# The scan's decay factors move from two SBUF buffers into three PSUM banks

## The chip, the cores and the metric

The kernel runs on one core of a Trainium2 chip. The core has five engines that work side by side and meet through semaphores: TensorE (PE, matrix products, writes PSUM only), VectorE (DVE), ScalarE (ACT), GpSimd (POOL, which reaches SBUF only) and SyncE (SP, which starts transfers here). SBUF is the working memory with 128 partitions; PSUM has eight banks of 512 fp32 numbers per partition. The metric is the device time of one execution in microseconds (us). Each engine works through its own list of instructions in order.

## The reference

Input are 64 images of 224 x 224 x 3. Everything is fp32.

```
h  = patches(x) @ W.T + b, a class token in front, + pos      # (64, 197, 192)
xs, z = split(h @ w_in.T)                                     # 384 each
xs = silu(causal depthwise conv over 4 tokens (xs))
delta_raw, B, C = split(xs @ w_xproj.T)                       # 1, 16, 16
delta = softplus(delta_raw @ w_dt.T + b_dt);  A = -exp(a_log) # A: 384 x 16
for each token t:                                             # the scan
    state = exp(delta_t * A) * state + delta_t * B_t * xs_t   # 384 x 16
    y_t = sum over n of C_t[n] * state[:, n] + d_param * xs_t
h1 = layernorm(h + (y * silu(z)) @ w_out.T)
qkv = h1 @ W_qkv.T + b + 2 * sum over the top 2 of 8 experts of p_e * B_e(A_e(h1))
out = layernorm(h1 + softmax(q k.T / 4) v @ W_proj.T + b)     # 12 heads of 16
```

## The kernel before

The 64 images are worked on in 32 pairs; a pair has T = 394 tokens (2 x 197). The 384 channels of the scan lie as three chunks of 128 partitions, so that a tile of the scan is 128 x 1182 (3 x 394). The 16 state numbers are worked on one after the other, and these 16 **steps** are the clock of the kernel: in one iteration the scan part of pair s runs its 16 steps, and between them stand pieces of the front of pair s+1 (patches, xz, conv, silu, raw, bc, the softplus), of the attention of pair s-1 and of the tail of pair s-2. The loop on the chip holds two such iterations.

For step n the scan part does this:
- ACT `decay(n)`: three ACTIVATEs with Exp write the factors exp(delta * A[n]) to `abar` (L520). Two buffers of it lie in SBUF (NA = 2). It waits until the scan that read the same buffer (scan n-2) is done. It is issued one step ahead (LEAD = 1).
- PE `b_row(n)` and `c_row(n)` (L941, L950): a matmul spreads row n of B or of C over 128 partitions into a PSUM bank. There are two banks for B and two for C (NBC = 2), so that a row waits for the reader of the row two before it. b_row runs two steps ahead.
- DVE `term(n)` (L743): state = dtx * B row. For n of 3, 5, 7 and 9, ACT instead copies the row to SBUF (`copy_b`, L533) and POOL multiplies (L437).
- DVE `scan(n)` (L756): one tensor_tensor_scan along the 1182 columns, state = abar * state + term. DVE `times_c(n)` (L749): times the C row.
- POOL `add_state(n)` (L426): yacc += state. Four state buffers (NU = 4).

After the 16 steps DVE forms y = yacc * silu(z) (L830, "yz"), PE multiplies it by w_out ("out0", "out1"), DVE and ACT normalize it ("norm"), and attention goes on: h1T, gate, spread, aw, v, k and q, 24 tiles of scores s0 to s23 whose row maxima DVE takes (L883), m (the maxima go into q), then 24 tiles t and six pv with the Exp on ACT, and r (the reciprocal of the sums). All of these use the attention banks in turn: the k-th entry of the list `uses` gets bank AB + k % NAB with NAB = 3 and waits for the last reader of that bank. The front has one bank (FB) for itself. Front work of DVE is the convolution, per chunk one L778 and three L781, and the split of B and C into bf16 parts (L788 to L796).

Which piece stands where is written out by hand in four tables, one for each engine (`pe_plan`, `act_plan`, `dve_plan`, `pool_plan`): a key n is the place in step n. In `part` of ACT, step n is copy_b(n+1) where POOL needs it, decay(n+1), the skip term at n = 1, then the pieces of n. In `part` of PE, step n is b_row(n+2), c_row(n), then the pieces of n. DVE has three places in a step: term(n+1), pieces of n, times_c(n-1), pieces of n+0.3, scan(n), pieces of n+0.6. POOL has term(n+1), add_state(n-1), pieces of n.

## Time and profile before

| | |
|---|---|
| three runs, median | 4878.76 us (4864.41 to 4884.38) |
| profiled execution, first to last instruction | 4881.9 us, inside the spread of the three; the profile has no separate time of it outside that span |
| DVE busy | 4206.5 us (86%), 4212 instructions |
| PE busy | 3539.0 us (72%), granted clock 0.850 of full speed |
| POOL busy | 3289.9 us (67%), 836 instructions |
| ACT busy | 2303.4 us (47%), 4546 instructions |
| weight loads of PE | 2561.5 us (52%) |
| first y of a pair | at 191.2 us, the 32nd at 4775.0 us |

Busy time is the time that an engine's instructions took, including what an instruction waited inside for a resource; idle time is what lies between them. A line number is a line of the kernel before; L520 stands for the ACTIVATE in `decay`, and so on. The granted clock of TensorE is a share of full speed, 2.4 GHz: 0.50 is 1.2 GHz.

### The profile page before, as it was taken

How to read it: one execution, taken by the hardware profiler on the slowest of the kernel's cores; microseconds unless marked ns; L12 is line 12 of the kernel's file. 1: busy time of each engine (PE TensorE's matmuls, PEld its weight loads, DVE VectorE, ACT ScalarE, POOL GpSimd, SP SyncE). 2: the span in 40 equal slices, each digit the busy share in tenths (PEclk: the TensorE clock that was granted, in tenths of full speed). 3: DMA queues.
4: the chain of work that ended last, by engine and by line, in shares of the span. 5: the costliest groups of instructions: out<-in, count | busy, mean ns of one | idle time of the engine just before them, and what ended most of it. 6: DMA issues, size and time to landing. Idle time of an engine off the chain costs nothing.

```text
span 4881.9 us, 59149 instructions
## 1 busy us (share of the span) xinstructions
PE 3539.0 (72%) x17344; PEld 2561.5 (52%) x17344; DVE 4206.5 (86%) x4212; ACT 2303.4 (47%) x4546; POOL 3289.9 (67%) x836
## 2 busy tenths in 40 slices
PE   4477777777777767778677777777777777777777
PEld 1255555555555555555555555555555555555555
DVE  6989888889888898888898888988888988889883
ACT  3445544545444455444454544554454545445543
POOL 4777666777667776667776677766677666767671
PEclk7788888888888889888888888888888888888888
DMA  1000000000000000000000000000000000000000
GB/s 62 10 1 13 13 13 14 13 1 13 13 14 13 1 13 13 14 13 13 1 14 13 13 14 1 14 13 13 14 11 3 13 13 14 13 1 13 3 3 6
DMA packets 22022, 56.62 MB, mean 12 GB/s; under 512 B 3292, under 2 KB 16796, under 8 KB 17564
## 3 DMA queue, kind: packets, MB, share of 16 engines
q1 hardware_dynamic: 18736, 49.80, 3.0%
q8 instruction: 183, 3.00, 0.3%
q10 hardware_dynamic: 2924, 2.35, 0.1%
q14 instruction: 179, 1.47, 0.1%
HBM read 42.47 MB, written 9.68 MB: 11 GB/s over the span
## 4 chain that ended last, share of the span: by engine, by line
DVE 36%; PE 21%; POOL 20%; issue 18%; ACT 3%; DVEq 1%; ACTq 0%; POOLq 0%; DMA 0%
POOL yacc L426 14%; DVE state L756 8%; PE PS L1087 6%; DVE state L749 5%; DVE cv L781 4%; DVE cv L778 4%; PE PS L1004 4%; DVE mpad L883 3%; POOL dt L467 3%; POOL dtx L470 3%; DVE bcrest L794 2%; DVE y L830 2%; PE PS L990 2%; DVE state L743 2%; PE PS L1063 2%
## 5 line engine op out<-in xcount | busy, mean ns | idle before, releaser
L426 POOL TENSOR_TENSOR yacc<-yacc,state 128x1182 f32<-128x1182 f32 x512 | 2083.7, 4070 | 1249.2 <-DVE state L749 1226.3
L756 DVE TENSOR_TENSOR_SCAN state<-abar,state 128x1182 f32<-128x1182 f32 x512 | 1510.0, 2949 | 0.0
L520 ACT ACTIVATE abar<-dt,negA 128x392 f32<-128x392 f32 x1536 | 839.1, 615 | 776.9 <-DVE state L756 745.6
L1087 PE MATMUL PS<-km,q 128*99 128x197 f32 x3072 | 621.0, 355 | 334.8 <-DVE mpad L883 332.9
L1110 PE MATMUL PS<-q,km 128*99 128x197 f32 x3072 | 662.9, 371 | 159.2 <-ACT o L674 114.9
L1087 PEld LDWEIGHTS PS<-km,q 128*99 128x99 f32 x3072 | 536.6, 178 | 425.9 <-DVE mpad L883 386.6
L749 DVE TENSOR_TENSOR state<-state,PS 128x1182 f32<-128x1182 f32 x512 | 704.8, 1377 | 10.3
L1110 PEld LDWEIGHTS PS<-q,km 128*99 128x99 f32 x3072 | 551.5, 186 | 256.0 <-ACT o L674 132.8
L437 POOL TENSOR_TENSOR state<-dtx,b_sb 128x1182 f32<-128x1182 f32 x128 | 486.0, 3797 | 178.7 <-ACT b_sb L533 178.7
L664 ACT ACTIVATE pT<-PS 99x394 f32<-99x394 f32 x768 | 364.5, 495 | 497.9 <-PE PS L1110 497.2
L743 DVE TENSOR_TENSOR state<-dtx,PS 128x1182 f32<-128x1182 f32 x384 | 525.4, 1369 | 81.1 <-POOL yacc L426 62.5
L883 DVE TENSOR_REDUCE mpad<-PS 99x2 f32<-99x394 f32 x768 | 400.0, 556 | 24.8 <-PE PS L1087 10.0
L941 PE MATMUL PS<-bc,sel_sb 96*128 96x394 bf16 x512 | 182.6, 367 | 217.6 <-DVE state L743 197.6
L1004 PE MATMUL PS<-wout_sb,y 128*99 128x192 f32 x768 | 199.0, 410 | 193.4 <-DVE y L830 193.4
L559 ACT ACTIVATE sz<-PS 128x394 f32<-128x394 f32 x96 | 47.9, 499 | 499.9 <-PE PS L981 499.9
L950 PE MATMUL PS<-bc,sel_sb 96*128 96x394 bf16 x512 | 187.8, 367 | 122.6 <-DVE state L749 122.6
L1004 PEld LDWEIGHTS PS<-wout_sb,y 128*99 128x99 f32 x768 | 160.4, 215 | 221.4 <-DVE y L830 180.1
L781 DVE SCALAR_TENSOR_TENSOR cv<-xpad,conv_sb,cv 128x394 f32<-128x394 f32 x288 | 250.6, 870 | 10.2
L980 PE MATMUL PS<-hT,win_sb 128*128 128x394 f32 x384 | 178.9, 550 | 58.5 <-ACT xpad L553 52.8
L941 PEld LDWEIGHTS PS<-bc,sel_sb 96*128 96x128 bf16 x512 | 54.0, 106 | 302.6 <-DVE state L743 213.1
L963 PE MATMUL PS<-xin,wpatch_sb 128*128 128x392 f32 x384 | 198.7, 688 | 12.5 <-DMA xin<-in_x_dram 12.5
L1122 PE MATMUL PS<-pT,va 99*32 99x197 f32 x3072 | 191.6, 383 | 0.5 <-ACT pT L664 0.5
(127 smaller groups left out, 5793.3 us busy)
## 6 DMA issues: line engine op xcount, KB each, us to landing
xin<-in_x_dram SPq DMA_DIRECT2D x32, 1176.0 KB, 5.9
out_dram<-pT SPq DMA_DIRECT2D x32, 148.5 KB
out_dram<-pT SPq DMA_DIRECT2D x32, 147.0 KB
win_sb<-in_w_in_dram SPq DMA_DIRECT2D x1, 768.0 KB, 6.8
wqk_sb<-in_w_qk_dram ACTq DMA_DIRECT2D x1, 768.0 KB
wpatch_sb<-in_w_patch_dram SPq DMA_DIRECT2D x1, 576.0 KB, 4.8
wout_sb<-in_w_out_dram ACTq DMA_DIRECT2D x1, 288.0 KB
wv_sb<-in_w_v_dram ACTq DMA_DIRECT2D x1, 288.0 KB
```

Source lines behind the costliest of these rows:

```text
L426: nc.gpsimd.tensor_tensor(flat(yacc), flat(yacc), flat(state[n % NU]), ALU.add).then_inc(state_summed, n_done.step(n))
L437: nc.gpsimd.tensor_tensor(state[n % NU][:], dtx[p.parity][:], b_sb[:].to_broadcast([128, DC, T]), ALU.mult).then_inc(pool_term, pu_done.st ...
L520: last = nc.scalar.activation(abar[n % NA][:, c, :, 1:], dt[b][:, c, :].rearrange("p (g t) -> p g t", g=G)[:, :, 1:], ACT.Exp, scale=negA[ ...
L664: nc.scalar.activation(pT[k % 2][:, kt, 2 * hp:2 * hp + 2, :].rearrange("p h t -> p (h t)"), PS[0:ROWS, bank(what), 0:T], ACT.Exp, scale=S ...
L743: TT(state[n % NU][:], dtx[p.parity][:], bb, ALU.mult).then_inc(input_term, u_done.step(n))
L749: TT(state[n % NU][:], state[n % NU][:], cb, ALU.mult).then_inc(c_applied, hc_done.step(n))
L756: nc.vector.tensor_tensor_scan(flat(state[n % NU]), abar[n % NA][:].rearrange("p c g t -> p (c g t)"), flat(state[n % NU]), 0.0, ALU.mult, ...
L781: STT(acc, xpad[:, c, :, j:j + LTOK], conv_sb[:, c, j:j + 1], acc, ALU.mult, ALU.add).then_inc(front_dve, f_dve.step(f"conv{c}{j}"))
L883: V.reduce_max(mpad[:, 2 * g + qt, 128 * j + MROW + i:128 * j + MROW + i + 2], PS[0:ROWS, bank(what), 0:T].rearrange("p (h t) -> p h t", h ...
L1004: MM(dst, y[:, j, cols(t)], wout_sb[:, j, :], start=(j == 0), stop=False)
L1087: last = MM(PS[0:ROWS, bank(what), i * LTOK:(i + 1) * LTOK], q[:, j, cols(2 * g + qt)], km[:, h, g * LTOK:(g + 1) * LTOK], start=True, sto ...
L1110: last = MM(PS[0:ROWS, bank(what), i * LTOK:(i + 1) * LTOK], km[:, h, cols(2 * g + kt)], q[:, h // QPC, g * LTOK:(g + 1) * LTOK], start=Tr ...
```

## The change

The three chunks of the decay factors lie side by side in PSUM banks 0 to 2 (1182 of their 1536 columns), once. decay(n) waits for scan(n-1). B has bank 3, C bank 4, attention banks 5 and 6 (NAB = 2), the front bank 7 as before. A B row or C row now waits for the reader of the row just before it. In the tables of PE and ACT most pieces get a key n + 0.5 or n + 0.6: PE does the pieces of n, then b_row(n+2) and c_row(n), then the pieces of n+0.5; ACT does copy_b(n+1), the pieces of n, decay(n+1), skip, then the pieces of n+0.6. Some score tiles move to another place on DVE and PE.

```diff
-        NA, NU = 2, 4
-        abar = [sb(f"abar{k}", [128, DC, G, LTOK]) for k in range(NA)]
+        NU = 4
...
-        BB, CB, AB, FB = 0, 2, 4, 7
-        NBC, NAB = 2, 3
+        BB, CB, AB, FB = 3, 4, 5, 7
+        NBC, NAB = 1, 2
+
+        abar = PS[:, 0:3, :].rearrange("p b t -> p (b t)")[:, 0:DC * T]
...
-        pe_plan = {0: ["patch0", "out0", "out1"], 1: ["proj", "patch1"], 2: ["h1T"],
-                   3: ["gate", "xz0", "spread"], 4: ["v", "k0", "q0", "xz1"], 5: ["k1", "q1", "xz2", "xz3"],
-                   6: score_plan[0:3] + ["xz4"] + score_plan[3:6] + ["xz5"], 7: score_plan[6:10],
-                   8: ["raw"] + score_plan[10:14], 9: score_plan[14:18] + ["bc"] + score_plan[18:24],
-                   10: ["m"] + value_plan[0:8], 11: value_plan[8:14], 12: value_plan[14:20],
-                   13: value_plan[20:26], 14: value_plan[26:28], 15: value_plan[28:30] + ["r"]}
-        act_plan = {1: ["norm"], 2: ["h1T"], 3: ["gate"], 4: ["v", "xz0", "fin", "k0", "q0", "xz1"],
-                    5: ["k1", "q1", "xz2", "xz3"], 6: ["xz4", "xz5"], 7: ["silu"], 8: ["raw"], 9: ["t000"],
-                    10: ["log"] + value_plan[1:8], 11: value_plan[8:17], 12: value_plan[17:23],
-                    13: value_plan[23:26], 14: value_plan[26:30], 15: ["r"]}
+        pe_plan = {0.5: ["patch0", "out0", "out1"], 1.5: ["proj", "patch1"], 2.5: ["h1T"],
+                   3: ["gate"], 3.5: ["spread", "xz0"], 4.5: ["v", "k0", "q0", "xz1"],
+                   5.5: ["k1", "q1", "xz2", "xz3"],
+                   6: score_plan[0:2], 6.5: score_plan[2:4] + ["xz4"] + score_plan[4:6] + ["xz5"],
+                   7: score_plan[6:9], 7.5: score_plan[9:11],
+                   8.5: ["raw"] + score_plan[11:14], 9: score_plan[14:18], 9.5: ["bc"] + score_plan[18:24],
+                   10: ["m"], 10.5: value_plan[0:8], 11.5: value_plan[8:14], 12.5: value_plan[14:20],
+                   13.5: value_plan[20:26], 14.5: value_plan[26:28], 15.5: value_plan[28:30] + ["r"]}
+        act_plan = {1.6: ["norm"], 2.6: ["h1T"], 3: ["gate"], 4: ["fin"], 4.6: ["v", "xz0", "k0", "q0", "xz1"],
+                    5.6: ["k1", "q1", "xz2", "xz3"], 6.6: ["xz4", "xz5"], 7.6: ["silu"], 8.6: ["raw"], 9.6: ["t000"],
+                    10.6: ["log"] + value_plan[1:8], 11.6: value_plan[8:17], 12.6: value_plan[17:23],
+                    13.6: value_plan[23:26], 14.6: value_plan[26:30], 15.6: ["r"]}
...
-                    6.6: score_plan[3:6], 7: score_plan[6:9], 7.3: ["s9"], 8.3: score_plan[10:12],
-                    8.6: score_plan[12:15], 9: score_plan[15:18], 9.3: score_plan[18:22],
-                    9.6: score_plan[22:24] + ["m"], 10.3: ["bc"], 11.6: ["chosen"]}
+                    6.6: score_plan[3:6], 7.3: score_plan[6:9], 7.6: score_plan[9:11],
+                    8.6: score_plan[11:15], 9.3: score_plan[15:18], 9.6: score_plan[18:24] + ["m"],
+                    10.3: ["bc"], 11.6: ["chosen"]}
...
-                if n >= NA:
-                    act.wait_ge(scanned, h_done.count(p, n - NA))
-                else:
-                    if p.has(-1):
-                        act.wait_ge(scanned, h_done.count(p.plus(-1), NST + n - NA))
+                if n >= 1:
+                    act.wait_ge(scanned, h_done.count(p, n - 1))
+                elif p.has(-1):
+                    act.wait_ge(scanned, h_done.count(p.plus(-1), NST - 1))
...
-                        abar[n % NA][:, c, :, 1:], dt[b][:, c, :].rearrange("p (g t) -> p g t", g=G)[:, :, 1:],
+                        abar[:, c * T:(c + 1) * T].rearrange("p (g t) -> p g t", g=G)[:, :, 1:], dt[b][:, c, :].rearrange("p (g t) -> p g t", g=G)[:, :, 1:],
...
                     if s and n + 1 in POOL_TERMS:
                         copy_b(s, n + 1)
+                    for w, p in works(act_plan, n, f, a, z):
+                        (front if p is f else attn)(p, w)
                     if s and n + LEAD < NST:
                         decay(s, n + LEAD)
                     if s and n == 1:
                         skip(s)
-                    for w, p in works(act_plan, n, f, a, z):
+                    for w, p in works(act_plan, n + 0.6, f, a, z):
                         (front if p is f else attn)(p, w)
...
-            for k in range(NA):
-                nc.vector.memset(abar[k][:], 0.0)
+            nc.vector.memset(abar, 0.0)
...
-                    flat(state[n % NU]), abar[n % NA][:].rearrange("p c g t -> p (c g t)"), flat(state[n % NU]),
+                    flat(state[n % NU]), abar, flat(state[n % NU]),
...
                 for n in steps:
+                    for w, p in works(pe_plan, n, f, a, z):
+                        (front if p is f else attn)(p, w)
                     if s:
                         if n + 2 < NST:
                             b_row(s, n + 2)
                         c_row(s, n)
-                    for w, p in works(pe_plan, n, f, a, z):
+                    for w, p in works(pe_plan, n + 0.5, f, a, z):
                         (front if p is f else attn)(p, w)
```

## Rows read from the trace of the kernel before

**Rows 1.** The page: the span, and busy time, share and count of each engine.

```profile
span 4881.9 us, 59149 instructions
...
PE 3539.0 (72%) x17344; PEld 2561.5 (52%) x17344; DVE 4206.5 (86%) x4212; ACT 2303.4 (47%) x4546; POOL 3289.9 (67%) x836
```

**Rows 2.** Groups by line and shape: busy us, mean ns | idle before, releasers.

```profile
L426 POOL TENSOR_TENSOR yacc<-yacc,state 128x1182 f32<-128x1182 f32 x512 | 2083.7, 4070 | 1249.2 <-DVE state L749 1226.3 <-POOL yacc L426 13.3 <-ACT yacc L542 8.5
L756 DVE TENSOR_TENSOR_SCAN state<-abar,state 128x1182 f32<-128x1182 f32 x512 | 1510.0, 2949 | 0.0
...
L743 DVE TENSOR_TENSOR state<-dtx,PS 128x1182 f32<-128x1182 f32 x384 | 525.4, 1369 | 81.1 <-POOL yacc L426 62.5 <-issue 10.7 <-POOL dtx L470 5.6
...
L883 DVE TENSOR_REDUCE mpad<-PS 99x2 f32<-99x394 f32 x768 | 400.0, 556 | 24.8 <-PE PS L1087 10.0
...
L781 DVE SCALAR_TENSOR_TENSOR cv<-xpad,conv_sb,cv 128x394 f32<-128x394 f32 x288 | 250.6, 870 | 10.2
...
L778 DVE TENSOR_SCALAR cv<-xpad,conv_sb 128x394 f32<-128x394 f32 x96 | 187.6, 1955 | 2.3 <-ACT xpad L553 2.3
...
L830 DVE TENSOR_TENSOR y<-yacc,sz 128x1182 f32<-128x1182 f32 x32 | 119.2, 3724 | 80.5 <-POOL yacc L426 80.5
```

**Rows 3.** Single lines: shortest/median/longest ns, first and last start in us.

```profile
L756 DVE TENSOR_TENSOR_SCAN state<-abar,state x512: 2586/2612/5103, 68.5 to 4766.2; 128x1182 f32<-128x1182 f32 x171
L778 DVE TENSOR_SCALAR cv<-xpad,conv_sb x96: 418/2792/2815, 25.8 to 4571.3; 128x394 f32<-128x394 f32 x96
L781 DVE SCALAR_TENSOR_TENSOR cv<-xpad,conv_sb,cv x288: 628/629/2929, 26.3 to 4573.1; 128x394 f32<-128x394 f32 x144
L792 DVE CAST bc<-bcrest x32: 359/1897/1973, 52.0 to 4610.9; 64x394 bf16<-64x394 f32 x32
L794 DVE TENSOR_TENSOR bcrest<-bcrest,bc x32: 557/4015/4019, 53.3 to 4612.8; 32x394 f32<-32x394 f32 x32
L830 DVE TENSOR_TENSOR y<-yacc,sz x32: 1359/3842/3848, 191.2 to 4775.0; 128x1182 f32<-128x1182 f32 x32
```

**Rows 4.** Timeline at the start of a pair: start us, duration us, instruction.

```profile
2412.12 2.68 POOL L426 TENSOR_TENSOR yacc<-yacc,state 128x1182 f32<-128x1182 f32 x1 [0.16 <-POOL yacc L426]
...
2413.36 3.91 DVE L756 TENSOR_TENSOR_SCAN state<-abar,state 128x1182 f32<-128x1182 f32 x1
...
2414.96 4.79 POOL L426 TENSOR_TENSOR yacc<-yacc,state 128x1182 f32<-128x1182 f32 x1 [0.16 <-POOL yacc L426]
```

**Rows 5.** Timeline of ACT, and one row of PE, in steps 4 to 8.

```profile
2456.63 0.31 ACT L641 ACTIVATE va<-PS 99x192 f32<-99x192 f32 x1
...
2458.06 0.50 ACT L553 ACTIVATE xpad<-PS 128x394 f32<-128x394 f32 x1
...
2460.97 2.95 ACT L647 ACTIVATE km<-PS,kmask_sb 128x394 f32<-128x394 f32 x6
...
2492.27 1.28 ACT L502 ACT_TABLE_LOAD   x1
2493.57 1.19 ACT L568 ACTIVATE xs<-cv 128x1182 f32<-128x1182 f32 x1
...
2494.81 2.25 PE L990 MATMUL PS<-xs,wraw_sb 128*128 128x394 f32 x6
...
2497.15 0.50 ACT L533 ACTIVATE b_sb<-PS 128x394 f32<-128x394 f32 x1
2497.54 1.64 ACT L520 ACTIVATE abar<-dt,negA 128x392 f32<-128x392 f32 x3
```

**Rows 6.** Busy time by stretch; columns: length, PE, PEld, DVE, ACT, POOL, granted clock, DMA.

```profile
2413.36:2561.85 148.49, 107.97 (x542) 78.61 (x541) 130.93 (x132) 71.84 (x142) 102.87 (x27) 0.87 0.04 11
...
2497.43:2515.70 18.27, 13.02 (x72) 10.46 (x70) 17.10 (x23) 9.06 (x15) 17.63 (x6) 1.00 0.00 1
...
2474.60:2483.80 9.20, 0.59 (x2) 0.00 (x0) 8.99 (x11) 0.50 (x1) 3.74 (x3) 0.75 0.00 0
2483.87:2488.00 4.13, 4.13 (x13) 3.70 (x14) 4.13 (x3) 0.00 (x0) 2.22 (x1) 0.50 0.02 4
```

## The prediction

> **What bounds the kernel now.** I read the page's busy shares first [rows 1]: VectorE (DVE) is busy for 4206.5 of 4881.9 us, and no other engine above 72%. The window table of one steady pair says the same: 130.9 of 148.5 us [rows 6]. So the time is DVE's queue, its work plus its waits, and each edit is priced by what it does to that queue. The groups by line [rows 2] and the spread inside them [rows 3] then show that much of DVE's "busy" is not work. A scan has a median of 2.612 us and a mean of 2.949; the first tap of the convolution (L778) takes 0.418 us at best and 1.955 on average; y (L830) 1.359 at best and 3.842 in the median. The timeline shows why [rows 4]. GpSimd's (POOL's) add at 2412.12 takes 2.68 us beside a DVE product with one operand in PSUM. The next one, at 2414.96, takes 4.79 while a scan with both operands in SBUF is running, and that scan takes 3.91. Such an instruction of DVE and one of POOL take turns, and the later one's wait is booked as its duration.
>
> **What the change gives.** With the factors in PSUM a scan has one operand in SBUF, like the product that ran beside POOL [rows 4], so I take its turns with POOL as gone. Per pair, from [rows 2, 3]: scans 16 x (2.949 - 2.612) = 5.4 us. POOL's add then takes 2.68 instead of 4.07 and is mostly over when DVE's other two-operand instructions come: L778 3 x (1.955 - 0.418) = 4.6, L781 9 x (0.870 - 0.629) = 2.2, L792 1.897 - 0.359 = 1.5, L794 4.015 - 0.557 = 3.5, y 3.842 - 1.359 = 2.5. Sum 19.7. DVE also waits for POOL's late sums before y (80.5 us) and before L743 (62.5 of its 81.1), 143.0 / 32 = 4.5 per pair. Of these 24.2 I take off 1.5: the split of the B and C rows still comes two instructions of 394 elements (0.6 each, as L781 at its shortest) behind the product that releases a POOL add of 2.68. **Gain 22.7 us per pair**; bounds 20 (y meets POOL's normalization) and 24.2.
> The scan's own duration from PSUM isn't in the trace. The bounds are 2.59 (its shortest) and 2.61 plus 0.1 (a product from PSUM, 1.369 in L743, against 1.359 from SBUF in y gives 0.01); I take 2.61. A decay stays 1.64 for its three parts [rows 5], bounds 1.5 and 1.8: no ACTIVATE that writes PSUM is in the trace.
> The Trainium skill ("ScalarE: Activation LUTs", What happens when an exp ACTIVATE runs) has ScalarE write PSUM faster than SBUF, but warns that this only helps if TensorE doesn't need most of PSUM. It names no size; a tenth off each decay would give back about 1 us per pair, and no row here shows it. The warning is the other half of this sum.
>
> **What it takes.** One buffer of factors: decay n+1 may start only when scan n has ended, not scan n-1. Between two scans DVE has 2 x 1.3 us of products, so the decay itself fits. But on ACT's queue everything in a slot n.6 now stands behind decay n+1, that is 1.64 us behind scan n's end, and before, it could run during or ahead of that scan. And with one B bank, row n+2 waits for the reader of row n+1; PE's queue behind it waits too. I walked through the 16 steps in program order with the best durations, from the start of scan 0. The waits of DVE that come up:
> - conv0 (step 4.6). From scan 4's end: decay 5 1.64, the four copies of v and the copy xz0 (2456.63 to 2458.56, 1.9 us [rows 5]) = 3.6; v's matmuls are held until the product of step 4, so up to 5.5. I take **4.5**; before, conv0 followed scan 4 at once.
> - conv2 (5.6). Decay 6 1.64, six copies of k1 2.95, q1 and xz2 0.4 each and 0.1 of latency = 5.5, against conv1's 0.42 + 3 x 0.63 = 2.3: **3.2** (2.5 to 4).
> - gate (3). h1T's two copies stand behind decay 3, then the matmuls of the gate, against one 1.3 us product on DVE: **2.6** (1 to 3).
> - res, aw (2, 3.3). proj0 now uses the bank of out0 and must wait for its normalization; spread stands behind C row 3, which waits for the product of row 2. With 1.1 off for the shorter wait of the last norm, **2.8** (0 to 5).
> - Step 8, the longest. From scan 7's end ACT does decay 8 (1.64), then silu with its two table loads up to B's copy, 2492.27 to 2497.65 = 5.4 [rows 5]: 7.1. Only then may PE make B row 10, and C row 8, raw (2.25 us [rows 5]) and the score tile s11 (four matmuls, estimated at half of 4 x 4.13 / 13 us of [rows 6], with latency 0.8) are queued behind it: 10.5. DVE has two maxima (0.5 each, L883), a product and a scan to do, 1.0 + 1.3 + 2.6 = 4.9: **5.6**, and 7.7 if PE, idle for 7 us by then, makes raw at its lower clock. After an idle stretch of this length (0.59 us busy in 9.20) PE's granted clock was 0.50, that is 1.2 GHz, and 13 matmuls filled 4.13 us; in busy stretches it is 1.00 [rows 6]. I take **6.5** (5 to 8.5).
> - Scores with two banks in place of three: DVE finds two tiles ready, not three, so each batch of three waits about 0.5, three times 1.4; and in step 9 six tiles wait for the one bc block and then come at PE's pace, another 3.6. **5** (2 to 6).
> - chosen (11.6) waits for decay 11, one ACTIVATE (1.19 as xs [rows 5]) and a pass of POOL (at least 2.68): 5.5 against DVE's 5.1; POOL's next add can take its turn first (+2.7). The decays 12 to 15 and the next pair's decay 0 stand behind softmax tiles and the last reciprocals: 0.2 to 0.8 each. Together **3** (0.5 to 6).
> - B row 1 waits for term 0 of the same pair, with term 1 behind it: **0.7**.
> Sum of the costs 4.5 + 3.2 + 2.6 + 2.8 + 6.5 + 5 + 3 + 0.7 = **28.3 us per pair**, bounds 15 and 39. The window of scan 7's end to the last maxima and q, 18.27 us now with DVE busy for 17.1 [rows 6], should be about 27 to 29.
> The Trainium skill (same page, What ACT_TABLE_LOAD costs) counts 2.66 us for a switch of tables, the drain included. The trace has a load of 1.28 us and the next ACTIVATE 0.02 after it [rows 5]; the measurement decides. By the page the step 8 chain would be 2.8 us longer, and about 85 us the whole.
>
> **Sum.** 28.3 - 22.7 = +5.6 us per pair. Between the first and the last y (191.2 to 4775.0 [rows 3]) lie 31 pairs of 147.9 us: +174. The tail of 107 us is attention alone, with two banks: +3. The first pair is scanned without attention, with the gain and few of the waits: -6. So 4881.9 + 171 = 5053 for the profiled execution. Its span is 3 us above the median of the three runs, 4878.76, and inside their spread, so I say **5050**.
>
> **Rivals.** (1) The port wins: the change is faster. The place is DVE's waits behind ACT's n.6 slots. If PE has always finished by the time ACT comes to them, conv0 costs 3.6, conv2 2.5, gate 1, res and aw nothing, the scores 2, step 8 5, the rest 3: 17 to 18, net -5: 4725. The time turns where the waits sum to 22.7. For it: 86% busy with a fifth of it being turns, surely removed. Against it: the step 8 chain and the one behind decay 5 are sums of measured work in one queue. (2) TensorE's clock: with more idle stretches, more of the matmuls that DVE waits for run at 0.50 (raw, h1T, spread, v, proj: each doubling adds 1 to 2 us), 4 us per pair more: 5170. For it: the idle stretch of [rows 6] was followed by such a piece. Against it: I have already put half of raw's doubling into step 8. (3) The two nearly cancel: within 0.5%. (4) The change doesn't do what it says: a scan with one operand in PSUM still takes turns with POOL. Then all costs and no gain, 28 x 31: some 5700; the row at 2412.12 speaks against it.
>
> **Chances and range.** The forecast 0.48 (its own range 4950 to 5130), the port wins 0.24, the clock 0.17, cancel 0.07, no relief 0.04. 0.5% is about what a measurement of this kernel tells from no change: slower by more than that 0.69, within it 0.07, faster 0.24. The range leaves out the better half of rival 1 and rival 4: 4740 to 5240.
>
> **What the profile after should show.** Scans with a mean of 2.61 and hardly a spread, POOL's L426 at a mean below 2.9, L778 near 0.45, y near 1.4: if not, rival 4. DVE's busy time some 600 us lower (near 3600) and its idle time near 1400: that is the whole argument. Waits of DVE for ACT's xpad copies before the convolution of some 7 us per pair, and before the maxima for L1087 some 8 to 11. If conv0 starts right after scan 4, or the maxima of step 8 right after scan 8, my reading of ACT's queue is wrong, and the kernel is faster. If the granted clock is well below 0.85, rival 2.

## The result and the profile after

The changed kernel takes **5442.86 us** (median of 4 runs, 5433.93 to 5447.42) against 4872.81 for the kernel before (4 runs, 4864.41 to 4884.38): a ratio of 1.1169, interval 1.1141 to 1.1197. It is 11.7% slower; forecast were 5050 us and a range up to 5240. The profiled execution grew from 4881.9 to 5445.6 us, and the time between two y from 147.9 to (5328.0 - 182.6) / 31 = 166.0 us: 18.1 more per pair, 561 of the 564 us. So it is the steady pairs that grew, not the ends.

The page of the kernel after, which answers to [rows 1]:

```profile
span 5445.6 us, 59177 instructions
...
PE 3791.7 (70%) x17344; PEld 2593.3 (48%) x17344; DVE 3821.5 (70%) x4211; ACT 2327.9 (43%) x4546; POOL 2213.3 (41%) x836
```

DVE is busy 385 us less than before and idle for 1624.1 us in place of 675.4, 949 more. 949 - 385 = 564, the growth of the span; the medians of the runs lie 570 us apart. PE does the same 17344 matmuls in 253 us more; its mean granted clock fell from 0.850 to 0.798.

Groups by line and shape (busy us, mean ns | idle before, releasers), which answer to [rows 2]; lines of this kernel are three higher on DVE, POOL and PE, two higher on ACT:

```profile
L429 POOL TENSOR_TENSOR yacc<-yacc,state 128x1182 f32<-128x1182 f32 x512 | 1375.8, 2687 | 2013.1 <-DVE state L752 1601.7 <-ACT yacc L544 404.0 <-POOL yacc L429 4.4
L759 DVE TENSOR_TENSOR_SCAN state<-PS,state 128x1182 f32<-128x1182 f32 x512 | 1336.7, 2611 | 34.9 <-ACT PS L522 34.0
L522 ACT ACTIVATE PS<-dt,negA 128x392 f32<-128x392 f32 x1536 | 823.9, 579 | 1649.8 <-DVE state L759 1620.3 <-issue 20.5 <-POOL dt L470 8.8
...
L804 DVE COPY_PREDICATED dt<-ex,dtx 128x1182 f32<-128x1182 uint32 x32 | 125.2, 3914 | 73.2 <-POOL ex L454 73.2
L826 DVE SCALAR_TENSOR_TENSOR shift<-mv,rs 99x4 f32<-99x4 f32 x64 | 73.2, 1144 | 49.6 <-ACT rs L619 30.0 <-ACT rs L605 19.5
L795 DVE CAST bc<-bcrest 64x394 bf16<-64x394 f32 x32 | 59.3, 1853 | 1.1
L833 DVE TENSOR_TENSOR y<-yacc,sz 128x1182 f32<-128x1182 f32 x32 | 46.2, 1443 | 2.9 <-POOL yacc L429 2.9
L781 DVE TENSOR_SCALAR cv<-xpad,conv_sb 128x394 f32<-128x394 f32 x96 | 45.7, 476 | 258.5 <-ACT xpad L555 258.5
...
L797 DVE TENSOR_TENSOR bcrest<-bcrest,bc 32x394 f32<-32x394 f32 x32 | 20.2, 631 | 1.1
```

Three groups of the kernel before, which [rows 2] doesn't have, for comparison with L522, L804 and L826:

```profile
L520 ACT ACTIVATE abar<-dt,negA 128x392 f32<-128x392 f32 x1536 | 839.1, 615 | 776.9 <-DVE state L756 745.6 <-issue 22.5 <-POOL dt L467 8.8
...
L801 DVE COPY_PREDICATED dt<-ex,dtx 128x1182 f32<-128x1182 uint32 x32 | 51.1, 1597 | 4.6 <-POOL ex L451 4.6
...
L823 DVE SCALAR_TENSOR_TENSOR shift<-mv,rs 99x4 f32<-99x4 f32 x64 | 10.4, 163 | 105.8 <-ACT rs L617 86.2 <-ACT rs L603 19.5
```

The reader is to see both halves of the change in these rows. Most of the turns between DVE and POOL are gone: a scan is 2.611 us (mean 2.949 in [rows 2]), POOL's add 2.687 (4.070), the first tap 0.476 (1.955), y 1.443 (3.724). The cast L795 (1.853 us) still takes them, and the copy L804 and the shift L826 newly do. And ACT is idle ahead of its decays, waiting for a scan, for 1620 us in place of 746. L781 shows the trade in one line: 142 us less busy, 256 more idle.

The list of DVE's waits in the kernel after; columns: us in total, times, longest:

```profile
DVE mpad L886 <- PE PS L1090: 429.1, 322, 14.9
DVE cv L781 <- ACT xpad L555: 258.5, 62, 5.8
DVE pT L898 <- PE PS L1021: 172.2, 64, 36.3
DVE state L746 <- PE PS L944: 154.0, 65, 7.1
DVE st L819 <- PE PS L1009: 123.5, 64, 6.4
DVE gs L846 <- PE PS L1041: 96.5, 32, 4.2
DVE aw L880 <- PE PS L1056: 75.9, 32, 2.4
DVE dt L804 <- POOL ex L454: 73.2, 32, 4.6
```

The longest single wait of a steady pair is the one at step 8, in the timeline:

```profile
2597.45 1.61 ACT L522 ACTIVATE PS<-dt,negA 128x392 f32<-128x392 f32 x3 [5.62 <-DVE state L759]
...
2599.56 2.61 DVE L759 TENSOR_TENSOR_SCAN state<-PS,state 128x1182 f32<-128x1182 f32 x1
...
2603.95 0.50 ACT L535 ACTIVATE b_sb<-PS 128x394 f32<-128x394 f32 x1
2604.51 0.51 PE L944 MATMUL PS<-bc,sel_sb 96*128 96x394 bf16 x1 [8.55 <-ACT b_sb L535]
...
2605.14 4.15 PE L993 MATMUL PS<-xs,wraw_sb 128*128 128x394 f32 x6
...
2610.53 1.24 DVE L886 TENSOR_REDUCE mpad<-PS 99x2 f32<-99x394 f32 x2 [8.35 <-PE PS L1090]
```

ACT finishes decay 8 at 2599.06, does silu and copies B's row at 2603.95; only then, after 8.55 us of idleness, may PE make the next B row. raw behind it takes 4.15 us, 2.25 in [rows 5]. The window of these matmuls (columns as in [rows 6]) shows why:

```profile
2508.73:2677.32 168.59, 120.95 (x542) 83.10 (x542) 119.23 (x132) 72.57 (x142) 68.32 (x26) 0.78 0.03 10
2604.80:2609.30 4.50, 4.50 (x9) 2.52 (x8) 0.00 (x0) 1.15 (x3) 4.50 (x2) 0.50 0.00 0
```

The granted clock is 0.50, that is 1.2 GHz, right behind the idle stretch, and DVE does nothing for the 4.5 us.

### The profile page after: what moved, and what is told of

Read it like the earlier page. It is cut to its first block, busy times and chain, and to the rows that moved or that the text cites. A ratio compares the mean times of both kernels' runs of the same rounds, so it can differ in the third digit from the quotient of the medians.

```text
span 5445.6 us, 59177 instructions
## 1 busy us (share of the span) xinstructions
PE 3791.7 (70%) x17344; PEld 2593.3 (48%) x17344; DVE 3821.5 (70%) x4211; ACT 2327.9 (43%) x4546; POOL 2213.3 (41%) x836
## 3 DMA queue, kind: packets, MB, share of 16 engines
q14 instruction: 179, 1.47, 0.1%
## 4 chain that ended last, share of the span: by engine, by line
PE 43%; DVE 27%; ACT 15%; issue 13%; ACTq 1%; DVEq 1%; POOL 1%; DMA 0%; POOLq 0%
DVE state L759 10%; PE PS L1090 8%; PE PS L1113 8%; ACT PS L522 6%; DVE state L752 5%; PE PS L993 4%; DVE state L746 4%; PE PS L966 3%; PE PS L1021 3%; PE PS L1135 2%; PE PS L1007 2%; PE PS L944 2%; PE PS L1125 2%; ACT km L649 2%; ACT L505 1%
## 5 line engine op out<-in xcount | busy, mean ns | idle before, releaser
L429 POOL TENSOR_TENSOR yacc<-yacc,state 128x1182 f32<-128x1182 f32 x512 | 1375.8, 2687 | 2013.1 <-DVE state L752 1601.7
L522 ACT ACTIVATE PS<-dt,negA 128x392 f32<-128x392 f32 x1536 | 823.9, 579 | 1649.8 <-DVE state L759 1620.3
L759 DVE TENSOR_TENSOR_SCAN state<-PS,state 128x1182 f32<-128x1182 f32 x512 | 1336.7, 2611 | 34.9 <-ACT PS L522 34.0
L440 POOL TENSOR_TENSOR state<-dtx,b_sb 128x1182 f32<-128x1182 f32 x128 | 325.9, 2546 | 778.1 <-ACT b_sb L535 778.1
L746 DVE TENSOR_TENSOR state<-dtx,PS 128x1182 f32<-128x1182 f32 x384 | 527.7, 1374 | 160.9 <-PE PS L944 154.0
L944 PE MATMUL PS<-bc,sel_sb 96*128 96x394 bf16 x512 | 213.0, 416 | 600.4 <-ACT b_sb L535 362.6
L953 PE MATMUL PS<-bc,sel_sb 96*128 96x394 bf16 x512 | 207.0, 404 | 320.9 <-DVE state L752 320.9
L944 PEld LDWEIGHTS PS<-bc,sel_sb 96*128 96x128 bf16 x512 | 55.3, 108 | 758.2 <-ACT b_sb L535 405.1
L953 PEld LDWEIGHTS PS<-bc,sel_sb 96*128 96x128 bf16 x512 | 53.6, 105 | 422.1 <-DVE state L752 403.8
L781 DVE TENSOR_SCALAR cv<-xpad,conv_sb 128x394 f32<-128x394 f32 x96 | 45.7, 476 | 258.5 <-ACT xpad L555 258.5
L454 POOL TENSOR_SCALAR ex<-ex 128x1182 f32<-128x1182 f32 x32 | 134.6, 4205 | 208.1 <-ACT dtx L597 208.1
L649 ACT ACTIVATE km<-PS,kmask_sb 128x394 f32<-128x394 f32 x384 | 190.3, 591 | 33.9 <-PE PS L1079 33.9
L1021 PE MATMUL PS<-wo_sb,o 128*99 128x192 f32 x768 | 141.6, 344 | 89.0 <-ACT h L611 84.4
```

Source lines behind the costliest of these rows:

```text
L429: nc.gpsimd.tensor_tensor(flat(yacc), flat(yacc), flat(state[n % NU]), ALU.add).then_inc(state_summed, n_done.step(n))
L440: nc.gpsimd.tensor_tensor(state[n % NU][:], dtx[p.parity][:], b_sb[:].to_broadcast([128, DC, T]), ALU.mult).then_inc(pool_term, pu_done.st ...
L522: last = nc.scalar.activation(abar[:, c * T:(c + 1) * T].rearrange("p (g t) -> p g t", g=G)[:, :, 1:], dt[b][:, c, :].rearrange("p (g t) - ...
L746: TT(state[n % NU][:], dtx[p.parity][:], bb, ALU.mult).then_inc(input_term, u_done.step(n))
L759: nc.vector.tensor_tensor_scan(flat(state[n % NU]), abar, flat(state[n % NU]), 0.0, ALU.mult, ALU.add).then_inc(scanned, h_done.step(n))
L944: MM(PS[:, BB + n % NBC, 0:T], sel_sb[:, n:n + 1].to_broadcast([96, 128]), bc[p.parity][:], start=True, stop=True).then_inc(b_broadcast, b ...
```

## The experiments

### Undoing the change step by step

All line numbers are those of each run's own file. u1 takes the kernel after and puts the factors back into SBUF, into one buffer. u2 gives it the second buffer, u3 the second bank for B and for C, u4 the third bank for attention; u4 has all buffers and banks of the kernel before and differs from it by the tables and their places alone. The kernel before took 4865.65 us in the same session.

```
 u1:  NA, NU = 1, 4;  abar in SBUF;  decay(n) waits for scan(n - NA)
 u2:  NA, NU = 2, 4
 u3: -BB, CB, AB, FB = 3, 4, 5, 7    +BB, CB, AB, FB = 0, 2, 5, 7
     -NBC, NAB = 1, 2                +NBC, NAB = 2, 2
 u4:  BB, CB, AB, FB = 0, 2, 4, 7;  NBC, NAB = 2, 3
```

> The changed kernel with its factors back in SBUF, still one buffer; banks and tables as changed. It takes away only the relief of the port. Theory A (the relief is real and worth about 20 us per pair, more than hidden by the new waits): scans near 2.9 us on average, POOL's adds near 4 us, the convolution's first tap above 1.2 us, time 5750 to 6100 us. Theory B (the new waits have pulled DVE and POOL apart anyway, so that the relief is worth little by now): 5450 to 5600 us.

> The kernel before in everything but the banks (one for B, one for C, two for attention) and the tables: two buffers of factors in SBUF. Against u1_one_sbuf_buffer it gives back the second buffer. Theory A (most of the new waits come from the decay that must wait for the scan just before it): 8 to 14 us per pair less than u1, DVE's waits for the xpad copies fall from 258 us to below 100. Theory B (the row banks and attention banks carry most of it): less than 4 us per pair under u1, and the wait for xpad stays above 150 us.

> As u2_two_sbuf_buffers, with two banks each for the B and C rows. Theory A (the long wait of step 8 is B row 10 held by the copy of B row 9, which stands behind silu): DVE's waits before the maxima fall by some 150 us or more against u2 and the time by 5 to 8 us per pair, 150 to 250 us. Theory B (that wait comes from the score tiles' two banks): no more than 50 us.

> The kernel before with nothing new but the tables and the two places of the pieces in the parts of PE and ACT; two SBUF buffers, two banks per row, three for attention. Theory A (the tables cost little by themselves where the buffers are there): 4850 to 4980 us, and u3 against it shows the attention banks at 2 to 5 us per pair. Theory B (the new order is itself a large part of the loss, since PE's pieces stand behind the rows): 5100 us or more.

Measured: u1 5737.49 us (ratio 1.1782, 1.1742 to 1.1822), u2 5393.62 (1.1087, 1.1065 to 1.1108), u3 5141.40 (1.0569, 1.0548 to 1.0589), u4 4921.36 (1.0115, 1.0095 to 1.0135). Read as a ladder, divided by 31 pairs:

| step | us | per pair |
|---|---|---|
| before to u4: the tables | +56 | 1.8 |
| u4 to u3: attention with two banks | +220 | 7.1 |
| u3 to u2: one bank each for B and C | +252 | 8.1 |
| u2 to u1: one buffer of factors | +344 | 11.1 |
| u1 to after: that buffer in PSUM | -295 | -9.5 |

u1's scans, by group, show that the turns are back:

```profile
L760 DVE TENSOR_TENSOR_SCAN state<-abar,state 128x1182 f32<-128x1182 f32 x512 | 1569.9, 3066 | 20.9 <-ACT abar L522 20.9
```

The placement in PSUM by itself is a gain, then, but of 9.5 us per pair, less than half of the 22.7 forecast, and u1 stays just below the 5750 that its expectation set as a border. Its turns are fewer than those of the kernel before, too: POOL's add has a mean of 3.54 us there (4.07 before), the first tap 1.19 (1.96). The four costs of the ladder sum to 872 us or 28.1 per pair, almost the 28.3 of the prediction; that agreement is deceptive, as r1 shows below, since in u1 to u4 DVE still spends time in turns with POOL, and what it spends there it need not wait for PE or ACT. The waits moved less cleanly than expected, too. The second buffer (u1 to u2) gave the time of theory A, 11.1 us per pair, but left the wait for xpad at 161.5 us, where A had asked for less than 100 and B for more than 150. With the row banks (u2 to u3) the time fell by 252 us, just above the 150 to 250 that had been expected, but the wait for the scores by only 75 (273.3 to 198.0), half of the 150 that theory A had asked for; more went at the B rows (164.1 to 5.1) and at xpad (161.5 to 37.2). The third attention bank (u4) was worth 7.1 us per pair, above the expected 2 to 5: the wait for the scores fell from 198.0 to 19.3, that of u3's L1022 from 192.0 to 103.6. The mean granted clock changed along the ladder as well, 0.873 (u4), 0.857 (u3), 0.798 (u2) and 0.794 (u1), so that each step holds what the clock made of it.

### The relief alone

r1 is u3 in which the scan reads its factors from one PSUM column that holds 0.5. The decays are still computed into SBUF, with their waits, but their values are not used: r1 leaves out their place in the result, and ACT's writing to PSUM.

```
+            nc.vector.memset(PS[:, 4, 0:1], 0.5)
...
-                    flat(state[n % NU]), abar[n % NA][:].rearrange("p c g t -> p (c g t)"), flat(state[n % NU]),
+                    flat(state[n % NU]), PS[:, 4, 0:1].to_broadcast([128, DC * T]), flat(state[n % NU]),
```

> u3_two_row_banks, whose layout leaves one PSUM bank free, with the scan reading its factors from a single constant column of that bank (0.5, repeated), while the decays are still computed into their two SBUF buffers and waited for; the result is not the reference's. So the port's relief comes with no new wait at all. Theory A (the relief is worth the turns that I counted, less those that the waits for PE already hid: 17 to 22 us per pair): 5141 minus 530 to 680, 4460 to 4610 us, scans at 2.61 us on average. Theory B (a shorter DVE queue only meets PE's and ACT's pieces earlier, so that it is worth what it was worth in the changed kernel, 295 us): 4800 to 4880 us.

Measured: 4582.67 us, ratio 0.9396 (0.9356 to 0.9436) to 4877.84 in its session. That is 559 us below u3, 18.0 per pair. Its scans, by group:

```profile
L761 DVE TENSOR_TENSOR_SCAN state<-PS,state 128x1182 f32<-128x1182 f32 x512 | 1336.7, 2611 | 0.6 <-ACT abar L522 0.6
```

These scans last as long as those of the kernel after. Where two buffers and two row banks are kept, the relief is worth 18.0; in the kernel after (u1 to after) 9.5. The other way round, one row bank and one buffer cost 5443 - 4583 = 860 us where the turns are gone, and 344 + 252 = 596 where they are there. The two edits are not additive, by some 8.5 us per pair. DVE's accounts in the profiled executions show two parts of that, of similar size. From u3 to r1 its busy time falls by 447 us (4222.0 to 3775.2), from u1 to the kernel after by 317 (4138.1 to 3821.5): the new waits had already pulled DVE and POOL apart, and fewer turns were left to remove. And its idle time falls by 111 us in the first case and rises by 50 in the second: there, a part of the turns became waits.

### One piece of ACT's queue

f1 is the kernel after with silu ahead of decay 8 on ACT instead of behind it.

```
-   6.6: ["xz4", "xz5"], 7.6: ["silu"], 8.6: ["raw"]
+   6.6: ["xz4", "xz5"], 7: ["silu"], 8.6: ["raw"]
```

> The changed kernel with silu on ACT ahead of decay 8 (key 7) in place of behind it (7.6). Theory A (the wait of 8.3 us in step 8 is ACT's chain decay 8, silu, copy of B row 9, then B row 10, raw, s11): the chain starts some 5 us earlier, the wait falls to about 3 us and the time to 5240 to 5300. Theory B (raw and the score tiles are what is late, or the wait only moves to decay 8): within 40 us of 5443.

Measured: 5298.99 us, ratio 1.0856 (1.0816 to 1.0896), 144 us below the kernel after. This is within the 5240 to 5300 of theory A. The wait for the scores fell by 178 us, in a profiled execution that was 164 us shorter, and the clock rose to 0.815:

```profile
DVE mpad L886 <- PE PS L1090: 250.9, 323, 15.5
```

One entry in one table is worth 144 us with all banks and buffers unchanged. The chain of step 8 was real: in the pair at 2531.76 of f1 the wait that had been 8.35 us is 2.25. Of these 6.1 us the time kept 144 / 31 = 4.6 per pair.

### Three scans in place of one

f2 is the kernel after with a scan, a bank and a count for each chunk of 128 channels, so that the first third of decay n+1 may start when the first third of scan n is done. f3 adds silu as in f1, and raw half a step earlier on PE.

```
 f2, DVE:
-   nc.vector.tensor_tensor_scan(flat(state[n % NU]), abar, flat(state[n % NU]), ...)
+   for c in range(DC):
+       dve.wait_ge(decayed, a_done.count(p, (n, c)))
+       nc.vector.tensor_tensor_scan(state[n % NU][:, c, :], PS[:, c, 0:T], state[n % NU][:, c, :], ...)
 f2, ACT, in decay(n) for each c:
+       act.wait_ge(scanned, h_done.count(p, (n - 1, c)))
 f3, besides:
-   8.5: ["raw"] + score_plan[11:14]
+   8: ["raw"], 8.5: score_plan[11:14]
-   7.6: ["silu"]
+   7: ["silu"]
```

> The changed kernel with the scan cut into its three chunks, one PSUM bank and one count of the semaphores each, so that a decay's first chunk may start when the scan's first chunk is done. Theory A (what stands behind a decay is late by its 1.6 us plus the end of the scan, and DVE waits for that at six places per pair): those places gain 1 to 1.7 us each, the extra 32 instructions cost 2 to 4 us per pair: 5250 to 5400 us, DVE's waits for xpad below 200 us. Theory B (PE at its lower clock sets these waits, not the decay): the waits hardly fall and the cost is left, 5480 to 5560 us.

> f2_three_scans with silu ahead of decay 8 on ACT and raw ahead of the B and C rows of step 8 on PE. Theory A (the waits are order, place by place): the whole wait of step 8 goes, 8 us per pair and with it some time at the lower clock, 5000 to 5150 us. Theory B (they are bound by the sum of PE's work): less than 150 us under f2_three_scans.

Measured: f2 5201.83 us, ratio 1.0657 (1.0619 to 1.0695), 241 us below the kernel after; f3 4979.26, ratio 1.0211 (1.0177 to 1.0245), 464 below. The scans of f2:

```profile
L758 DVE TENSOR_TENSOR_SCAN state<-PS,state 128x394 f32<-128x394 f32 x1536 | 1385.0, 956 | 1.5 <-ACT PS L521 1.5
```

Cutting the scan costs 48 us of DVE's time (1385.0 against 1336.7), 1.6 per pair where 2 to 4 had been expected, and lets the next decay begin 1.7 us earlier (2.611 less 0.956). Both runs came out below the ranges of their theory A, f2 below 5250 and f3 below 5000. Only f2's wait for xpad, 206.5 us, is just above what had been expected at most; in f3 the wait for the scores fell to 174.6, with L1020 (197.6) and xpad (210.8) now the largest.

### The same banks with another order

g1 is f3 with the tables mended at the other waits of the list; g2 has g1's tables and the single scan, that is the banks and the one buffer of the kernel after; g3 has g1's tables on the two SBUF buffers and the banks of the kernel before.

```
 PE  -1.5: ["proj", "patch1"]                        +1.5: ["patch1", "proj"]
     -3: ["gate"], 3.5: ["spread", "xz0"],           +3: ["gate", "spread"], 3.5: ["xz0"],
     -4.5: ["v", "k0", "q0", "xz1"]                  +4: ["v"], 4.5: ["k0", "q0", "xz1"]
     -5.5: ["k1", "q1", "xz2", "xz3"]                +5.5: ["xz2", "k1", "q1", "xz3"]
     -9: score_plan[14:18],                          +9: score_plan[14:17] + ["bc"] + score_plan[17:18],
     -9.5: ["bc"] + score_plan[18:24]                +9.5: score_plan[18:24]
 ACT -4: ["fin"], 4.6: ["v", "xz0", "k0", "q0", "xz1"]   +4: ["fin", "v", "xz0"], 4.6: ["k0", "q0", "xz1"]
     -5.6: ["k1", "q1", "xz2", "xz3"]                +5.6: ["xz2", "k1", "q1", "xz3"]
     -10.6: ["log"] + value_plan[1:8]                +10: ["log"], 10.6: value_plan[1:8]
 DVE -1.6: ["norm", "patch0"], 2: ["res"],           +1.6: ["patch0", "norm"],
     -2.6: ["patch1"]                                +2.6: ["res", "patch1"]
```

> f3_silu_raw_three_scans with the other places mended in the tables: v and xz0 of step 4 ahead of the rows and of decay 5; spread right behind gate; patch1 ahead of proj and its first half ahead of norm on DVE; res behind scan 2; xz2 ahead of k1; bc ahead of s17; log ahead of decay 11. Banks and single buffer as in the changed kernel. Theory A (each wait is an order that can be changed, and the relief of the port then stays as gain): conv0 gives back 5 us, conv2 2, res and gate 4 to 5, spread 2, chosen 3, bc 1 to 2 per pair: 4979 minus 450 to 600, 4380 to 4530 us, 7 to 10% under the kernel before. Theory B (three banks for the factors leave too few for the rest, whatever the order): 4850 us or more.

> g1_new_order_three_scans with the scan in one piece, as in the changed kernel: how much the cutting is worth once the order is mended. Theory A (the cutting helped only where work stood behind a decay): 50 to 130 us over g1. Theory B (the single buffer is a cost of its own): 200 us or more over g1, as f2 stood to the changed kernel.

> The tables of g1 on the buffers of the kernel before: two SBUF buffers, two banks per row, three for attention. It tells whether g1's gain is the port's or the tables'. Theory A (the tables only take away waits that this kernel hardly has, and its time is DVE's work and the turns with POOL): 4780 to 4930 us. Theory B (the gain is the tables'): below 4650 us.

Measured against 4880.67 us in their session: g1 **4581.17** (0.9401, 0.9360 to 0.9441), g2 4715.73 (0.9673, 0.9642 to 0.9705), g3 4917.95 (1.0088, 1.0055 to 1.0120). g1 is 51 us above what theory A had expected of it at most. It is the best version, 6% faster than the kernel before. g2 is 135 us above g1, just outside the 50 to 130 of its theory A and far from the 200 of B; g3 is within the range of its theory A. The waits of g2:

```profile
DVE mpad L886 <- PE PS L1090: 191.9, 263, 15.6
DVE state L746 <- PE PS L944: 180.8, 125, 5.8
DVE hT L771 <- PE PS L1009: 126.1, 30, 5.2
DVE state L759 <- ACT PS L522: 91.0, 97, 5.0
DVE pT L898 <- PE PS L1021: 71.8, 34, 35.7
```

g2 and the kernel after have the same tiles in the same places and the same work; they differ in its order on three queues (silu and raw as in f3 included). 727 us lie between them. A part of that is TensorE's clock, 0.864 in g2: its 17344 matmuls are busy for 3562.3 us in place of 3791.7. The convolution's wait for xpad, 258.5 us in the kernel after, isn't in g2's list, and in its group it is 2.9; the wait for the scores is down by 237; the one for B rows is up by 27. g3, in which the factors stay in SBUF, gains nothing by the same tables: they mend what one buffer and one row bank had made late, and are no gain of their own.

### The wait at the start of a pair

The prediction had no term for the wait of term 0: B row 0 of the next pair stands behind r on PE. It is in the timeline of the kernel after, and larger than several terms that were counted:

```profile
2669.36 4.31 PE L1135 MATMUL PS<-o,swap_sb 128*128 128x394 f32 x6 [0.43 <-ACT o L676]
...
2673.45 0.54 PE L944 MATMUL PS<-bc,sel_sb 96*128 96x394 bf16 x1
...
2674.03 1.39 DVE L746 TENSOR_TENSOR state<-dtx,PS 128x1182 f32<-128x1182 f32 x1 [3.14 <-PE PS L944]
```

h1 is the kernel after with that row ahead of r:

```
 PE, part:
-                    b_row(s, 0)
                     b_row(s, 1)
...
+                    if n + 1 == NST:
+                        (the pieces value_plan[28:30])
+                        if f:
+                            b_row(f, 0)
-   15.5: value_plan[28:30] + ["r"]
+   15.5: ["r"]
```

> The changed kernel with one alteration on TensorE's queue: B row 0 of the next pair is issued ahead of r of the pair in attention, where it stood behind it. Theory A (the wait of term 0 for B row 0 behind r, 3.1 us at the start of each pair, is a cost of its own that the forecast left out): the product's wait for L944 falls from 154.0 to about 55 us, what r delays is covered, and the time falls by 80 to 110 us, to some 5335 to 5365. Theory B (the wait is only a place where the queues meet; what comes next, the decay of step 0 and 1 behind r's copies or the patches behind the rows, takes it over): L944's wait falls as much, but other waits rise and the time falls by less than 40 us, above 5400.

Measured: 5446.07 us, ratio 1.1165 (1.1127 to 1.1204). No difference from the kernel after can be told. Its waits for L944 fell from 154.0 to 48.1 us, 106 less, and nothing of that was kept. The list of waits, and one group:

```profile
DVE mpad L886 <- PE PS L1090: 458.9, 354, 14.9
...
DVE pT L898 <- PE PS L1021: 198.2, 64, 36.3
...
DVE st L819 <- PE PS L1009: 78.6, 48, 6.3
...
DVE state L759 <- ACT PS L522: 65.3, 93, 1.8
DVE state L746 <- PE PS L944: 48.1, 35, 3.3
```

```profile
L826 DVE SCALAR_TENSOR_TENSOR shift<-mv,rs 99x4 f32<-99x4 f32 x64 | 109.4, 1710 | 52.6 <-ACT rs L619 30.0 <-ACT rs L605 22.6
```

Against the kernel after: L944 -106, the statistics (L1009) -45; the scores +30, L1021 +26, the decays +31, the shift (busy) +36, a wait for nothing the profile shows ahead of L746 +25. The sum is -3. In h1's timeline of the same pair's end one can follow it:

```profile
2670.04 1.38 DVE L746 TENSOR_TENSOR state<-dtx,PS 128x1182 f32<-128x1182 f32 x1
...
2672.19 1.39 DVE L746 TENSOR_TENSOR state<-dtx,PS 128x1182 f32<-128x1182 f32 x1 [0.77 <-PE PS L944]
...
2675.36 2.62 DVE L759 TENSOR_TENSOR_SCAN state<-PS,state 128x1182 f32<-128x1182 f32 x1 [1.78 <-ACT PS L522]
...
2688.06 2.39 DVE L826 SCALAR_TENSOR_TENSOR shift<-mv,rs 99x4 f32<-99x4 f32 x1 [0.80 <-ACT rs L605]
...
2695.32 0.56 DVE L898 TENSOR_TENSOR pT<-PS,h 99x384 f32<-99x384 f32 x1 [4.39 <-PE PS L1021]
```

Term 0 no longer waits; but scan 0 now waits 1.78 us for its decay, which stands behind r's copies and reciprocal on ACT; the shift then meets POOL and takes 2.39 us in place of 0.16; and what depends on it, the matmuls of L1021, comes hardly earlier: the L898 above starts at 2695.32, and at 2695.82 in the kernel after, where scan 15 had also begun 0.76 us later. The theory that the wait is only the place where queues meet holds, in its strongest form.

## Why the prediction was right in direction and wrong in size

**Right.** Scans at 2.61 without spread, POOL's add at 2.69 (forecast below 2.9), L781 at 0.476 (near 0.45), y at a median of 1.366 (near 1.4). POOL's late sums, 4.5 us per pair before, are gone from the waits (4.2 us in all remain). So the rival in which a scan from PSUM still takes turns falls, and r1 shows the relief alone at 18.0 us per pair, between what the text took for it (22.7) and the 9.5 that remained in the kernel after. "The port wins" falls as well: conv0 and the maxima of step 8 waited as the walk said. From scan 7's end to the last maxima and q it was 30.8 us (2597.42 to 2628.25), where 27 to 29 had been forecast.

**The terms, forecast and measured, us per pair.** Each measured wait is its total over 32 pairs, or the window shown.

| term | forecast | measured |
|---|---|---|
| conv0 and conv2 | 4.5 + 3.2 | 8.1 (5.5 and 2.9 in the pair at 2565) |
| step 8 | 6.5 | 8.35, of which raw's lower clock 1.9 |
| other waits for scores | 5 | 13.4 - 8.35 = 5.1 |
| gate | 2.6 | 3.0 |
| chosen and decays | 3 | 73.2 / 32 = 2.3 of wait, 2.3 of new turns, 1.1 of decays: 5.7 |
| res, aw | 2.8 | L1021 (172.2 - 105.8) / 32 = 2.1; aw (75.9 - 21.6) / 32 = 1.7 |
| shift meets POOL | none | (73.2 - 10.4) / 32 = 2.0 |
| B row 1, and row 0 at the pair's start | 0.7 | 4.8 |

The measured column sums to 40.9; with 1.8 off for the shorter wait of the last norm's shift ((86.2 - 30.0) / 32; the forecast of 2.8 had 1.1 for it), 39.1, the upper bound that the prediction gave for its costs. The prediction's range didn't use that bound: costs of 39 with a gain of 20 make +19 us per pair, some 5470 us, and the range ended at 5240. What fell away is 561 / 32 = 17.5 of turns (below) and 4.3 of waits for POOL, 21.8 against a forecast of 22.7. 39.1 - 21.8 and 0.7 more busy time of the maxima make 18.0 of the 18.1 measured. That the sum closes is bookkeeping of DVE's time after the fact; it doesn't show what each term would give back.

**The step that failed** is "Sum of the costs ... = 28.3 us per pair": of the 12.5 us per pair between the forecast of +5.6 and the measured +18.1, the row at the pair's start is 4.1, chosen and decays 2.7, the shift 2.0, step 8 1.9 (raw had been given half of its doubling, which explains 1.2 of it) and the relief 0.9; the convolution, the gate and the other scores came within 0.5. Seen by DVE's two accounts, of the 393 us between 5053 and the profiled 5445.6, 221 are busy time of DVE above the "near 3600", and the other 171 are waits. The busy part is for the most part turns with POOL that the text had not looked for. The groups that lost turns, scan, taps, y and the B and C split, fell by 561 us, less than 19.7 x 32 = 630, mostly because the cast of bcrest (L795) kept its 1.85 us where the sum of 19.7 had given it 0.36; the 1.5 us that the text took off for the split covers this. But POOL's adds, now short and early, met other instructions of DVE, which the text had not priced, or not in full: chosen +74 us (L804, mean 1.60 before and 3.91 now) and the shift +63. In the timeline a POOL add starts at 2644.57 and chosen at 2644.65, and chosen takes 3.96 us. The maxima's busy time grew by 23 us, but that isn't turns: the mean of one grew only from 0.556 to 0.564, and the rest is that two of them now overlap less often. An engine made faster moved its work under other work; the prediction had allowed for that with 1.5 us at the split and with up to 2.7 at chosen, and nowhere else.

**The clock** was one of the rivals, and its sign came: 0.798, PE busy 253 us longer. It is a part of the cause, raw's 1.9 us of the 8.35 for one, but no run changed the clock alone, and in f1, f2 and g2 it rose together with the time that was won; in h1 it rose to 0.808, and no time was won. How much of the 253 us lay on DVE's path stays open.

**The port's rule.** In [rows 4] and here an instruction of DVE with two operands in SBUF and one of POOL take turns, and with one of the two in PSUM they don't. Two SBUF inputs aren't needed for it: the cast L795 reads one tile in SBUF and writes another, and takes 1.88 us at 2631.94 beside the POOL add of 2630.92 to 2633.61, where its like took 0.36 at its shortest ([rows 3], L792). The Trainium skill ("SBUF — State Buffer", Who interferes with whom) states this for a DVE instruction with two SBUF inputs against a POOL instruction that reads SBUF. The trace agrees for the scans: with one operand in PSUM all 512 of them take between 2.599 and 2.666 us, and before the longest took 5.103 [rows 3].

**What is shown, and what isn't.** It is shown that reading the factors from PSUM speeds the kernel up where nothing else is taken (r1), that one buffer, one row bank for each of B and C, and two attention banks cost some 7 to 11 us per pair each under these tables while the turns are there (the ladder), and that with the same banks and buffer another order is 727 us faster than the kernel after and 3.3% faster than the kernel before (g2). What the missing banks and buffer still cost under g2's order isn't shown: r1 was not run with those tables. What failed deeper than the single numbers is the method of adding waits: h1 took away 106 us of waits for nothing, f1 took away 178 for 144 (164 in the profiled execution). A walk of one engine's waits gives their places; what one of them is worth depends on whether the next thing it releases is itself late. It isn't shown how the 727 us divide over the entries of the tables, nor why at some pairs of h1 term 0 waits some 2 us for nothing that the profile names.

## What to carry to other kernels

Before a buffer depth is cut, list for each in-order queue what stands between the buffer's release and the next piece that the bounding engine needs, and mend the order in the same edit: here the order alone was worth 727 us, more than the 570 us that the change had cost. Relief and cost on one engine aren't additive: new waits leave fewer turns to remove, and a part of what is removed becomes time spent waiting for the engine that is late (18.0 us per pair alone, 9.5 together). Let the range of a forecast follow the bounds of its terms: here the terms allowed what was measured, and the range did not. And when an engine gets faster, look for the instructions that its work will newly overlap.

## What the runs showed of the hardware

- An ACTIVATE of 128x392 with Exp takes 579 ns on average when it writes PSUM (L522, median 574) and 615 when it writes SBUF (the same group before, median 609), 6% less. The three of a decay overlap, and ACT's busy time in them fell by only 15 us in all (839.1 to 823.9), 0.5 per pair, half of the 1 us that the prediction had named for a tenth off. The Trainium skill ("ScalarE: Activation LUTs", Step-by-step: what each stage is for) has PSUM as the quicker destination, without a size, and warns of TensorE's need of the banks; the trace agrees with the first, and the ladder above bears out the second, with 220 us for the third attention bank and 252 for the second row banks.
- A scan of 1182 columns takes 2.611 us, one of 394 0.956. Three in a row overlap a little: their busy time is 1385.0 / 512 = 2.705 us, 0.09 more than one long scan and not the 0.26 that the sum of three durations gives.
- Small instructions take turns with POOL, too: in h1 the scalar_tensor_tensor of 99x4 at 2688.06 took 2.39 us, 0.30 us behind the start of a POOL add of 2.67; the same one of the kernel after, at 2692.42 and behind the end of that add, took 0.16. Over the kernel after it took 161 ns at its shortest and 2181 at its longest, and copy_predicated over 128x1182 1.47 and 4.05 us. Both ends of each, shortest/median/longest, stand in the lines of the kernel after:

```profile
L826 DVE SCALAR_TENSOR_TENSOR shift<-mv,rs x64: 161/479/2181, 194.6 to 5440.6; 99x4 f32<-99x4 f32 x64
...
L804 DVE COPY_PREDICATED dt<-ex,dtx x32: 1469/3966/4050, 58.4 to 5154.1; 128x1182 f32<-128x1182 uint32 x32
```
